# A two-layer decoder on one core: four groups written out instead of looped, and attention prologues in another order and other PSUM banks

## The chip, the cores and the metric

The kernel runs on one core of one Trainium2 chip. The metric is the device time of one execution in microseconds (us); the median of a few runs counts. Short names: PE is TensorE's matmul stream and PEld its weight loads, DVE is VectorE, ACT is ScalarE, POOL is GpSimd, SP is SyncE. PSUM has eight banks of 128x512 f32, called bank 0 to 7 here; the kernel holds all of them as one tensor `ps`.

## The reference, cut to what matters

16 sequences of 128 tokens with 128 features pass through two layers; each step ends in `x = layernorm(x + f(x))`:

```python
x = ln(x + mamba_moe_0(x))        # selective scan of 16 states, then 8 experts, 2 of them gated in
x = ln(x + attention_x(x, ctx))   # 16 heads of 8; keys and values: the 128 tokens and 77 context rows
x = ln(x + attention_f(x))        # 16 heads, 128 keys, then routed gates
x = ln(x + mamba_1(x))            # selective scan of 16 states
x = ln(x + attention_r(x, ctx))   # 16 heads with rotation, 77 context keys, masked
x = ln(x + experts_1(x))          # 8 experts, 2 of them, with a capacity over all tokens
```

Each attention is `softmax(q k^T * scale) v` per head and sequence.

## The kernel before, in words

**Groups.** The 16 sequences are four groups of four (`GROUPS = 4`, `SEQ = 4`, 512 tokens each). For each group the whole chain up to attention r is run; then a tail runs the last experts for all groups. Nothing but the order within each engine's program and semaphore counts orders the work: five programs (sync, gpsimd, tensor, scalar, vector), each with its own loop over the groups (`Fori`, lines 308, 687, 1011, 1344 and one of SP). In the loop the group number is a register, so every semaphore count that a wait compares with is worked out with register instructions. SP's loops and the two loops of the tail (over `experts(1, g)`) stand as they are in both kernels.

**Within a group** the order is: scan 0 (`mamba(0, g)`), gates, experts 0, norm 2, attention x, norm 3, attention f, its gates, norm 4, `prepare`, scan 1 (`mamba(1, g)`), norm 5, attention r. Scan 0 of the next group takes inputs that were made during this group, so PE can begin it when the last matmul of attention r (line 746, `proj_r`) is issued.

**A scan.** For each of 16 states: PE spreads a row of B over the partitions (line 436), DVE multiplies it by the step (line 1176) and scans (line 1181), POOL multiplies the result by the row of C (line 326), PE adds it up over the states (line 424). ACT makes the decays (line 915) and copies the C rows (line 903). For states 1, 5, 9 and 13 POOL does DVE's multiplication (`drive`, line 314).

**An attention** (`attend`, in each of the three programs). `scores(j, p)` writes, for sequence j and block of keys p, 32 small matmuls into banks 0 to 3. Attention x has two blocks (128 own keys, 77 of context), f and r have one. DVE takes the maximum of each head from the banks (`top`, line 1235) and splits it in two bf16 parts (`split_tops`). PE turns the maxima into rows (`turn_tops`, line 586, bank 0), ACT copies them (`copy_tops`, line 970). Then `batch` computes the transposed scores of three units at a time into banks 4 to 6 (line 599) and subtracts the maxima with another matmul (line 603), ACT takes the exponential (line 984), and `products` multiplies by the values into bank 7 (line 622). The order of the prologue on PE is

```python
for p in range(len(blocks)):
    scores(0, p)                      # for p > 0: after top(0, p - 1) has read banks 0 to 3
    stay_awake(4, 9 if p == 0 else 6) # matmuls of no use that keep the engine running
turn_tops(0)
scores(1, 0)                          # after copy_tops(0) has read bank 0
for j in range(SEQ): batch(j, (0, 1, 2)); ...
```

Ahead of attention x the query, key and value projections of the tokens go to banks 0, 1 and 3; ACT makes four masked copies of the queries (line 1026), DVE adds the biases of keys (line 1388) and values (line 1192); PE waits for all of it (`qkv_x`, `q_masked_x`) and then begins `scores(0, 0)`.

Of the kernel before, what the change touches and what calls it, by code (L numbers as in the profile page):

```python
# [20 lines left out]
ALU = mybir.AluOpType  # L21
ACT = mybir.ActivationFunctionType
# [67 lines left out]
def decoder_kernel(nc, x_t, ctx_t, params, selectors, w_in, w_out, mask, out):  # L90
    with ExitStack() as ctx:
# [112 lines left out]
        def W(name):  # L204
            a, b = COLUMN[name]
            return pw[:, a:b]
# [16 lines left out]
        def quad(r):  # L223
            return slice(32 * r, 32 * r + 32)
# [9 lines left out]
        block = ctx.enter_context(nc.Block())  # L234

        DRIVE, C_BANK = (0, 2), (6, 7)


        POOL_STATES = (1, 5, 9, 13)
# [62 lines left out]
        @block.gpsimd  # L302
        def _(pool):

            pool.wait_ge(S("rest_in"), 16)
            pool.dma_start(moe_in[:, :, :], w_in[:, 0, :, :]).then_inc(S("moe_in0"), 16)
            pool.dma_start(moe_out[:, :, :, :], w_out[:, 0, :, :, :]).then_inc(S("moe_in0"), 16)
            with pool.Fori(0, GROUPS) as g:
                for l in range(2):
                    turn = g * 2 + l  # L310

                    def drive(s):
                        pool.wait_ge(S("b_copied"), turn * len(POOL_STATES) + POOL_STATES.index(s) + 1)
                        pool.tensor_tensor(driven[:, :, :], steps,  # L314
                                           b_sb[:, :].unsqueeze(1).broadcast_to([128, HALF, TOK]),
                                           ALU.mult).then_inc(S("driven"), 1)

                    steps = dtu0 if l == 0 else dtu
                    pool.wait_ge(S("dtu0" if l == 0 else "dtu"), g + 1)
                    drive(POOL_STATES[0])  # L320
                    for n in range(NS):
                        pool.wait_ge(S("c_copied"), turn * NS + n + 1)
                        pool.wait_ge(S("scan"), turn * NS + n + 1)
                        if n >= 2:
                            pool.wait_ge(S("summed"), turn * (NS + 1) + n)
                        pool.tensor_tensor(hc[:, n % 2, :, :], hs[:, n % 2, :, :],  # L326
                                           c_sb[n % 2][:, :].unsqueeze(1).broadcast_to([128, HALF, TOK]),
                                           ALU.mult).then_inc(S("hc"), 1)
                        if n + 3 in POOL_STATES:
                            drive(n + 3)  # L330
# [3 lines left out]
        def _(pe):  # L334
            def stay_awake(bank, n):


                for _ in range(n):
                    pe.matmul(ps[:, bank, :], ident16[:, :], ident16[:, :].unsqueeze(1).broadcast_to([128, 4, L]),  # L339
                              start=True, stop=True)  # L340
# [220 lines left out]
            def attend(a, g):  # L561
# [2 lines left out]

                def scores(j, p):

                    n, at, keys = blocks[p]
                    if j or p:
                        pe.wait_ge(S("maxed"), blocks_before(a, g) + j * len(blocks) + p)
                    if j and p == 0:  # L570
                        pe.wait_ge(S("tops_copied"), nth(a, g) + j)
                    if a == "r":
                        for r in range(4):
                            pe.matmul(ps[:, r, 0:4 * CTX], ident16[:, :], mask_rows[:, :, :], start=True, stop=False)
                    for i in range(4):
                        for r in range(4):
                            mm = pe.matmul(ps[:, r, i * keys:(i + 1) * keys], qm[quad(r), i, j * L:(j + 1) * L],  # L577
                                           kt[quad(r), j, at:at + keys], start=(a != "r"),
                                           stop=(a != "r" or i == 3))
                    mm.then_inc(S("scores"), 1)  # L580

                def turn_tops(j):

                    pe.wait_ge(S("tops"), nth(a, g) + j + 1)
                    for i in range(4):
                        mm = pe.matmul(ps[:, 0, i * L:(i + 1) * L], tops[:, i, :], ident16[:, :], start=True, stop=True)
                    mm.then_inc(S("tops_turned"), 1)

                def batch(j, us):
# [49 lines left out]
                        mm = pe.transpose(ps[:, 0, j * L:(j + 1) * L], hq[:, j, :], ident)  # L639
                    mm.then_inc(S(f"back_{a}"), 1)  # L640

                for p in range(len(blocks)):
                    scores(0, p)
                    stay_awake(4, 9 if p == 0 else 6)
                turn_tops(0)
                scores(1, 0)
                for j in range(SEQ):
                    batch(j, (0, 1, 2))
                    if j:
# [34 lines left out]
            ahead_bc()  # L684
            ahead_dt(1)
            pe.wait_ge(S("sel_in"), 16)
            with pe.Fori(0, GROUPS) as g:
                mamba(0, g)
                norm(1, g, None, None, lambda: ahead_x(g + 2))
                pe.wait_ge(S("n1"), g + 1)  # L690
# [6 lines left out]
                norm(2, g, res[:, :], lambda: pe.wait_ge(S("res2"), g + 1))  # L697

                pe.wait_ge(S("n2"), g + 1)
                pe.matmul(ps[:, 0, :], W("xq"), x1[:, :], start=True, stop=True).then_inc(S("q_mm_x"), 1)  # L700
                pe.matmul(ps[:, 1, :], W("xk"), x1[:, :], start=True, stop=True).then_inc(S("k_mm_x"), 1)
                values(x1[:, :], "v_mm_x", 3, W("xv"), L)
                stay_awake(5, 6)
                pe.wait_ge(S("qkv_x"), g + 1)
                pe.wait_ge(S("q_masked_x"), g * 4 + 4)
                attend("x", g)
                norm(3, g, res[:, :], lambda: pe.wait_ge(S("head_x"), g * 2 + 2))

# [65 lines left out]
        def _(act):  # L774
# [189 lines left out]
            def attend(a, g, scale):  # L964
                units = [keys for n, at, keys in BLOCKS[a] for r in range(4)]

                def copy_tops(j):

                    act.wait_ge(S("tops_turned"), nth(a, g) + j + 1)
                    act.activation(top_rows[:, j % 2, :], ps[:, 0, :], ACT.Copy).then_inc(S("tops_copied"), 1)  # L970

                def copy_product(j):

# [34 lines left out]
            ahead_low(1)  # L1008
            ahead_exp(1)
            ahead_ln(1)  # L1010
            with act.Fori(0, GROUPS) as g:
                mamba(0, g)
                ahead_square(g + 2)
                ahead_root(g + 2)
# [8 lines left out]

                act.wait_ge(S("q_mm_x"), g + 1)
                for i in range(4):
                    act.activation(qm[:, i, :], ps[:, 0, :], ACT.Identity, bias=bqm[:, i:i + 1],
                                   scale=W("head_mask")[:, i:i + 1]).then_inc(S("q_masked_x"), 1)
                attend("x", g, DH ** -0.5)
                norm(3, g)
# [35 lines left out]
        def _(dve):  # L1065
# [162 lines left out]
            def attend(a, g, c, between=None):  # L1228
                blocks = BLOCKS[a]

                def top(j, p):

                    n, at, keys = blocks[p]
                    dve.wait_ge(S("scores"), blocks_before(a, g) + j * len(blocks) + p + 1)
                    dve.tensor_reduce(mx[:, p, :].rearrange("p (r i) -> p r i", r=4),  # L1235
                                      ps[:, 0:4, 0:4 * keys].rearrange("p r (i t) -> p r i t", i=4),
                                      AX.X, ALU.max).then_inc(S("maxed"), 1)

                def split_tops(j):
# [101 lines left out]
            ahead_correct(1, c)  # L1341
            ahead_delta(1)
            ahead_split(1, c)
            with dve.Fori(0, GROUPS) as g:
                c = Chain(dve, S("dve_order"), g * DVE_LINKS)
                mamba(0, g, c)
                ahead_guard(g + 2)
# [37 lines left out]
                norm(2, g, None, x1[:, :], "n2")  # L1385

                dve.wait_ge(S("k_mm_x"), g * 2 + 2)
                dve.tensor_scalar(kt[:, :, 0:L], seqs(ps[:, 1, :]), W("xbk"), None, ALU.add)
                dve.wait_ge(S("v_mm_x"), g * 2 + 2)
                value(3, L, 0, "xbv").then_inc(S("qkv_x"), 1)  # L1390
                attend("x", g, c)
                norm(3, g, None, x2[:, :], "n3")

# [242 lines left out]
```

## Time and profile before

| what | value |
|---|---|
| median of 3 runs | 1891.45 us (1890.18 to 1898.0) |
| the profiled execution | 1895.15 us; its span in the trace 1893.4 us |
| mean granted TensorE clock | 0.962 of full speed |
| busy: PE, DVE, ACT, POOL | 83%, 51%, 46%, 20% |
| first maximum of attention x starts, by group | 185.08, 580.31, 969.77, 1362.94 us |

A row of the timeline gives start, length in us, engine, line, operation, tiles and count, and in brackets how long the engine had been idle before and which engine and line ended the idle time. A row of the chain of waits gives start, length and what the end of the program hung on at that time; "issue" there is time in which nothing that the profile shows was waited for.

### The profile page before, as it was taken

How to read it: one execution, taken by the hardware profiler on the slowest of the kernel's cores; microseconds unless marked ns; L12 is line 12 of the kernel's file. 1: busy time of each engine (PE TensorE's matmuls, PEld its weight loads, DVE VectorE, ACT ScalarE, POOL GpSimd, SP SyncE). 2: the span in 40 equal slices, each digit the busy share in tenths (PEclk: the TensorE clock that was granted, in tenths of full speed). 3: DMA queues.
4: the chain of work that ended last, by engine and by line, in shares of the span. 5: the costliest groups of instructions: out<-in, count | busy, mean ns of one | idle time of the engine just before them, and what ended most of it. 6: DMA issues, size and time to landing. Idle time of an engine off the chain costs nothing.

```text
span 1893.4 us, 23988 instructions
## 1 busy us (share of the span) xinstructions
PE 1564.0 (83%) x8524; PEld 701.5 (37%) x8556; DVE 961.8 (51%) x1355; ACT 876.1 (46%) x1460; POOL 375.1 (20%) x166
## 2 busy tenths in 40 slices
PE   3789887797798786877987878878888788899998
PEld 1234443242344332332443423324444234444343
DVE  4943336857634349567343486594334784322222
ACT  4633435545444356454333464453343644344544
POOL 0800001805300007235000054180000270000000
PEclk8999989999999999999999989899998999899999
DMA  4000000000000000000000000000200000000000
GB/s 176 6 1 0 2 1 1 1 5 7 0 1 2 1 1 0 5 8 0 1 1 1 1 0 4 3 6 1 89 2 1 1 0 1 0 1 6 6 0 11
DMA packets 3122, 16.75 MB, mean 9 GB/s; under 512 B 465, under 2 KB 977, under 8 KB 2257
## 3 DMA queue, kind: packets, MB, share of 16 engines
q1 hardware_dynamic: 2704, 10.90, 1.6%
q0 software_dynamic: 288, 4.19, 0.5%
q8 instruction: 73, 1.20, 0.3%
q14 instruction: 57, 0.46, 0.1%
HBM read 14.05 MB, written 1.05 MB: 8 GB/s over the span
## 4 chain that ended last, share of the span: by engine, by line
PE 58%; DVE 18%; issue 9%; POOL 7%; ACT 7%; DMA 0%; another core or an unknown queue 0%; DVEq 0%; POOLq 0%; ACTq 0%; SPq 0%
PE ps L506 12%; PE ps L523 11%; POOL arena L326 6%; PE ps L599 5%; DVE arena L1181 4%; PE ps L577 4%; PE ps L622 4%; PE ps L424 3%; DVE mx L1235 3%; DVE ps L1176 2%; PE ps L603 2%; PE ps L339 1%; POOL driven L314 1%; PE ps L351 1%; PE ps L632 1%
## 5 line engine op out<-in xcount | busy, mean ns | idle before, releaser
L949 ACT ACTIVATE arena<-ps 128x512 f32<-128x512 f32 x256 | 152.2, 597 | 274.4 <-PE ps L523 274.3
L506 PE MATMUL ps<-arena,moe_out 128*128 128x512 f32 x512 | 265.4, 600 | 15.8 <-ACT arena L949 15.8
L424 PE MATMUL ps<-arena,pw 128*128 128x512 f32 x512 | 242.3, 596 | 13.0 <-POOL arena L326 12.9
L1181 DVE TENSOR_TENSOR_SCAN arena<-dA,ps 128x1024 f32<-128x1024 f32 x96 | 219.5, 2287 | 17.9 <-DVE ps L1176 16.2
L314 POOL TENSOR_TENSOR driven<-shared,b_sb 128x1024 f32<-128x1024 f32 x16 | 37.6, 2353 | 880.1 <-DVE shared L1159 880.1
L984 ACT ACTIVATE arena<-ps 128x512 f32<-128x512 f32 (+1 forms) x256 | 136.6, 593 | 147.8 <-PE ps L603 64.6
L1217 DVE TENSOR_TENSOR arena<-ps,arena 128x512 f32<-128x512 f32 x64 | 44.3, 692 | 306.7 <-ACT arena L941 266.6
L1235 DVE TENSOR_REDUCE mx<-ps 128x16 f32<-128x2048 f32 (+1 forms) x64 | 119.5, 1867 | 135.2 <-PE ps L577 135.2
L326 POOL TENSOR_TENSOR arena<-arena,sq 128x1024 f32<-128x1024 f32 x64 | 150.8, 2356 | 56.1 <-PE ps L424 31.3
L326 POOL TENSOR_TENSOR arena<-arena,rs 128x1024 f32<-128x1024 f32 x64 | 150.5, 2352 | 15.9 <-DVE arena L1181 15.0
L506 PEld LDWEIGHTS ps<-arena,moe_out 128*128 128x128 f32 x512 | 97.4, 192 | 142.7 <-issue 127.4
L424 PEld LDWEIGHTS ps<-arena,pw 128*128 128x128 f32 x512 | 95.6, 190 | 108.1 <-issue 76.3
L523 PE MATMUL ps<-x,moe_in 128*128 (+1 forms) x256 | 133.3, 605 | 0.0
L523 PE MATMUL ps<-even_result,moe_in 128*128 128x512 f32 x256 | 132.0, 600 | 0.0
L448 PE MATMUL ps<-bcs,sel 96*128 96x512 bf16 x160 | 64.6, 414 | 78.9 <-DVE ps L1176 27.9
L599 PE MATMUL ps<-shared 32*128 32x512 f32 (+1 forms) x512 | 126.4, 637 | 3.2 <-ACT arena L984 3.2
L339 PE MATMUL ps<-ident 128*128 128x512 bf16 x430 | 115.6, 403 | 0.0
L436 PE MATMUL ps<-bcs,sel 96*128 96x512 bf16 x192 | 60.3, 397 | 53.6 <-DVE arena L1181 33.0
L577 PE MATMUL ps<-shared 32*128 32x77 f32 (+1 forms) x2048 | 79.0, 294 | 20.1 <-DVE shared L1402 9.2
L915 ACT ACTIVATE dA<-rb,a_neg 128x508 f32<-128x508 f32 x96 | 63.9, 712 | 63.1 <-DVE arena L1181 57.2
L915 ACT ACTIVATE dA<-shared,a_neg 128x508 f32<-128x508 f32 x96 | 63.9, 712 | 60.6 <-DVE arena L1181 58.7
L622 PE MATMUL ps<-arena,vp 77*32 77x128 f32 (+1 forms) x2048 | 72.2, 284 | 19.6 <-ACT arena L984 19.6
(313 smaller groups left out, 2115.8 us busy)
## 6 DMA issues: line engine op xcount, KB each, us to landing
pw<-params SPq DMA_DIRECT2D x1, 2169.0 KB, 13.3
moe_in<-w_in POOLq DMA_DIRECT2D x1, 2048.0 KB, 7.9
moe_out<-w_out POOLq DMA_DIRECT2D x1, 2048.0 KB, 12.0
moe_in<-w_in SPq DMA_DIRECT2D x1, 2048.0 KB, 9.2
moe_out<-w_out SPq DMA_DIRECT2D x1, 2048.0 KB, 13.7
x_in<-x_t SPq DMA_DIRECT2D x5, 256.0 KB, 3.1
out<-even_result SPq DMA_DIRECT2D x4, 256.0 KB, 2.3
sel<-selectors SPq DMA_DIRECT2D x1, 768.0 KB, 8.7
```

Of the source, the lines that this page charges most:

```text
L326: pool.tensor_tensor(hc[:, n % 2, :, :], hs[:, n % 2, :, :], c_sb[n % 2][:, :].unsqueeze(1).broadcast_to([128, HALF, TOK]), ALU.mult).then ...
L339: pe.matmul(ps[:, bank, :], ident16[:, :], ident16[:, :].unsqueeze(1).broadcast_to([128, 4, L]), start=True, stop=True)
L424: mm = pe.matmul(ps[:, 4 + h, :], ident, seed[:, h, :] if n < 0 else hc[:, n % 2, h, :], start=(n < 0), stop=(n == NS - 1))
L506: mm = pe.matmul(ps[:, 2 + e % 2, :], moe_out[:, e, f, :], gelu[:, i % 4, :], start=(f == 0), stop=(f == SLICES - 1))
L523: pe.matmul(ps[:, i % 2, :], moe_in[:, e, f * 128:(f + 1) * 128], src, start=True, stop=True).then_inc(S("up"), 1)
L577: mm = pe.matmul(ps[:, r, i * keys:(i + 1) * keys], qm[quad(r), i, j * L:(j + 1) * L], kt[quad(r), j, at:at + keys], start=(a != "r"), sto ...
L599: pe.matmul(ps[0:keys, 4 + (k + u) % 3, :], kt[quad(r), j, at:at + keys], qm[quad(r), :, j * L:(j + 1) * L], start=True, stop=False)
L622: mm = pe.matmul(ps[quad(r), 7, i * L:(i + 1) * L], vp[0:keys, n, j, 4 * r + i, :], pt[0:keys, 4 * b + r, i * L:(i + 1) * L], start=(b == ...
L949: act.activation(gelu[:, i % 4, :], ps[:, i % 2, :], ACT.Gelu).then_inc(S("gelu"), 1)
L984: act.activation(pt[0:keys, u, :], ps[0:keys, 4 + k % 3, :], ACT.Exp, scale=scale).then_inc(S("exp"), 1)
L1181: dve.tensor_tensor_scan(hs[:, n % 2, :, :].rearrange("p h t -> p (h t)"), decays.rearrange("p h t -> p (h t)"), drive.rearrange("p h t -> ...
L1235: dve.tensor_reduce(mx[:, p, :].rearrange("p (r i) -> p r i", r=4), ps[:, 0:4, 0:4 * keys].rearrange("p r (i t) -> p r i t", i=4), AX.X, A ...
```

## The change

1. The loops over groups of POOL, PE, ACT and DVE become Python loops: four copies one behind the other, with constants for all semaphore counts of these four programs. SP's loops stay.
2. Attention x: the three projections of the tokens go to banks 4, 5 and 6. PE no longer waits for all four masked copies and the values ahead of the attention: it waits for the keys (`kt_x`, new), and within `scores(0, 0)` for each masked copy before the eight matmuls that read it. `scores(0, 1)` goes to banks 4 to 7, after a wait for the values (`qkv_x`), and no longer waits for `top(0, 0)`.
3. All attentions: the maxima of sequence 0 are turned into bank 7 (`TOP_BANK`) and `scores(1, 0)` stands ahead of `turn_tops(0)`, with a wait for `top(0, 0)` alone. DVE waits for its own `tops` ahead of `top(1, 0)`.
4. Matmuls of no use: 9 + 6 in the prologue of x become none (and 6 ahead of it become 2); 9 in f and in r become 6.

```diff
+        TOP_BANK = (7, 0, 0, 0)
 # gpsimd, tensor, scalar, vector programs:
-            with pool.Fori(0, GROUPS) as g:
+            for g in range(GROUPS):
...
 # tensor, scores(j, p):
-                    if j or p:
+                    first = 4 if j == 0 and p else 0
+                    if j == 1 and p == 0:
+                        pe.wait_ge(S("maxed"), blocks_before(a, g) + 1)
+                    elif j:
                         pe.wait_ge(S("maxed"), blocks_before(a, g) + j * len(blocks) + p)
-                    if j and p == 0:
+                    if j > 1 and p == 0:
                         pe.wait_ge(S("tops_copied"), nth(a, g) + j)
...
                     for i in range(4):
+                        if a == "x" and j == 0 and p == 0:
+                            pe.wait_ge(S("q_masked_x"), g * 4 + i + 1)
                         for r in range(4):
-                            mm = pe.matmul(ps[:, r, i * keys:(i + 1) * keys], qm[quad(r), i, j * L:(j + 1) * L],
+                            mm = pe.matmul(ps[:, first + r, i * keys:(i + 1) * keys], qm[quad(r), i, j * L:(j + 1) * L],
...
 # tensor, turn_tops(j):
-                        mm = pe.matmul(ps[:, 0, i * L:(i + 1) * L], tops[:, i, :], ident16[:, :], start=True, stop=True)
+                        mm = pe.matmul(ps[:, TOP_BANK[j], i * L:(i + 1) * L], tops[:, i, :], ident16[:, :], start=True, stop=True)
...
 # tensor, prologue of attend:
-                for p in range(len(blocks)):
-                    scores(0, p)
-                    stay_awake(4, 9 if p == 0 else 6)
+                scores(0, 0)
+                if len(blocks) == 2:
+                    pe.wait_ge(S("qkv_x"), g + 1)
+                    scores(0, 1)
+                else:
+                    stay_awake(4, 6)
+                scores(1, 0)
                 turn_tops(0)
-                scores(1, 0)
...
 # tensor, ahead of attention x:
-                pe.matmul(ps[:, 0, :], W("xq"), x1[:, :], start=True, stop=True).then_inc(S("q_mm_x"), 1)
-                pe.matmul(ps[:, 1, :], W("xk"), x1[:, :], start=True, stop=True).then_inc(S("k_mm_x"), 1)
-                values(x1[:, :], "v_mm_x", 3, W("xv"), L)
-                stay_awake(5, 6)
-                pe.wait_ge(S("qkv_x"), g + 1)
-                pe.wait_ge(S("q_masked_x"), g * 4 + 4)
+                pe.matmul(ps[:, 4, :], W("xq"), x1[:, :], start=True, stop=True).then_inc(S("q_mm_x"), 1)
+                pe.matmul(ps[:, 5, :], W("xk"), x1[:, :], start=True, stop=True).then_inc(S("k_mm_x"), 1)
+                values(x1[:, :], "v_mm_x", 6, W("xv"), L)
+                stay_awake(7, 2)
+                pe.wait_ge(S("kt_x"), g + 1)
                 attend("x", g)
...
 # vector, top(j, p):
+                    first = 4 if j == 0 and p else 0
+                    if j == 1 and p == 0:
+                        dve.wait_ge(S("tops"), nth(a, g) + 1)
...
-                                      ps[:, 0:4, 0:4 * keys].rearrange("p r (i t) -> p r i t", i=4),
+                                      ps[:, first:first + 4, 0:4 * keys].rearrange("p r (i t) -> p r i t", i=4),
...
 # vector, ahead of attention x:
-                dve.tensor_scalar(kt[:, :, 0:L], seqs(ps[:, 1, :]), W("xbk"), None, ALU.add)
+                dve.tensor_scalar(kt[:, :, 0:L], seqs(ps[:, 5, :]), W("xbk"), None, ALU.add).then_inc(S("kt_x"), 1)
```

The copies of ACT (`copy_tops`, the masked copies) and the value bias of DVE read the new banks in the same way.

## Rows read from the trace of the kernel before

**Rows 1.** The page of the kernel before: busy time by engine, and the chain's shares.

```profile
PE 1564.0 (83%) x8524; PEld 701.5 (37%) x8556; DVE 961.8 (51%) x1355; ACT 876.1 (46%) x1460; POOL 375.1 (20%) x166
...
PE 58%; DVE 18%; issue 9%; POOL 7%; ACT 7%; DMA 0%; another core or an unknown queue 0%; DVEq 0%; POOLq 0%; ACTq 0%; SPq 0%
```

**Rows 2.** Timeline at the end of group 0: start, length, engine, line, operation, idle time before.

```profile
434.86 1.12 PE L746 MATMUL ps<-shared,pw 128*128 128x512 f32 x2 [0.38 <-DVE shared L1270]
...
436.10 0.75 DVE L1484 SCALAR_TENSOR_TENSOR res<-ps,pw,even_result 128x512 f32<-128x512 f32 x1 [1.30 <-PE ps L746]
...
438.56 0.60 PE L436 MATMUL ps<-bcs,sel 96*128 96x512 bf16 x2 [2.58 <-issue]
...
439.53 1.23 DVE L1176 TENSOR_TENSOR ps<-ps,ab 128x1024 f32<-128x1024 f32 x1 [2.67 <-PE ps L436]
```

**Rows 3.** Chain of waits, at the other two group ends: start, length, what.

```profile
826.00 2.73 issue
...
1219.72 2.46 issue
```

**Rows 4.** Timeline, start of the first attention (x) of group 0.

```profile
180.91 2.78 ACT L1026 ACTIVATE shared<-ps,bqm,pw 128x512 f32<-128x512 f32 x4 [1.94 <-PE ps L700]
...
182.66 0.89 DVE L1192 TENSOR_TENSOR vp<-ps,pw 128x128 f32<-128x128 f32 x4
...
183.84 1.17 PE L577 MATMUL ps<-shared 32*128 32x128 f32 x32
...
185.08 2.29 DVE L1235 TENSOR_REDUCE mx<-ps 128x16 f32<-128x2048 f32 x1 [1.54 <-PE ps L577]
...
188.63 1.44 DVE L1235 TENSOR_REDUCE mx<-ps 128x16 f32<-128x1232 f32 x1 [1.25 <-PE ps L577]
...
191.27 0.60 ACT L970 ACTIVATE top_rows<-ps 128x512 bf16<-128x512 f32 x1 [7.58 <-PE ps L586]
...
192.98 1.06 PE L599 MATMUL ps<-shared 32*128 32x512 f32 x6
...
194.40 1.57 ACT L984 ACTIVATE arena<-ps 128x512 f32<-128x512 f32 x3 [2.53 <-remote]
...
199.12 0.40 PE L586 MATMUL ps<-ident,tops 128*128 128x128 bf16 x4 [0.74 <-DVE tops L1249]
```

**Rows 5.** Timeline, start of the second attention (f) of group 1.

```profile
647.62 2.29 DVE L1235 TENSOR_REDUCE mx<-ps 128x16 f32<-128x2048 f32 x1 [1.30 <-PE ps L577]
...
650.48 0.40 PE L586 MATMUL ps<-ident,tops 128*128 128x128 bf16 x4 [0.87 <-DVE tops L1249]
...
652.62 1.06 PE L599 MATMUL ps<-shared 32*128 32x512 f32 x6
...
655.84 0.40 PE L586 MATMUL ps<-ident,tops 128*128 128x128 bf16 x4 [1.41 <-DVE tops L1249]
...
658.95 1.94 PE L622 MATMUL ps<-arena,vp 128*32 128x128 f32 x32
```

**Rows 6.** Timeline, start of the third attention (r) of group 1.

```profile
790.21 1.44 DVE L1235 TENSOR_REDUCE mx<-ps 128x16 f32<-128x1232 f32 x1 [1.28 <-PE ps L577]
...
793.39 0.68 PE L574 MATMUL ps<-mask_rows,ident 128*128 128x308 bf16 x4 [0.78 <-ACT top_rows L970]
...
794.95 1.03 PE L599 MATMUL ps<-shared 32*77 32x512 f32 x6
```

**Rows 7.** Windows: start and end, then busy time by engine, TensorE clock, DMA.

```profile
184.00:193.00 9.00, 6.98 (x116) 4.35 (x119) 4.34 (x5) 0.60 (x1) 0.00 (x0) 1.00 0.01 2
657.00:667.00 10.00, 9.84 (x149) 6.35 (x149) 3.97 (x6) 3.86 (x7) 0.00 (x0) 0.83 0.01 2
440.00:447.00 7.00, 6.18 (x12) 2.40 (x12) 6.07 (x4) 4.02 (x8) 6.02 (x3) 0.53 0.00 0
```

**Rows 8.** Waits by line (us in total, times, longest), and one row of a scan's timeline.

```profile
DVE arena L1181 <- DVE ps L1176: 16.2, 85, 0.2
...
463.55 2.36 POOL L326 TENSOR_TENSOR arena<-arena,sq 128x1024 f32<-128x1024 f32 x1 [1.44 <-PE ps L424]
```

More of the change, by code:

```diff
@@ L686, in _ @@
             pe.wait_ge(S("sel_in"), 16)
-            with pe.Fori(0, GROUPS) as g:
+            for g in range(GROUPS):
                 mamba(0, g)
@@ L969, in copy_tops @@
                     act.wait_ge(S("tops_turned"), nth(a, g) + j + 1)
-                    act.activation(top_rows[:, j % 2, :], ps[:, 0, :], ACT.Copy).then_inc(S("tops_copied"), 1)
+                    act.activation(top_rows[:, j % 2, :], ps[:, TOP_BANK[j], :], ACT.Copy).then_inc(S("tops_copied"), 1)
                 def copy_product(j):
@@ L1010, in _ @@
             ahead_ln(1)
-            with act.Fori(0, GROUPS) as g:
+            for g in range(GROUPS):
                 mamba(0, g)
@@ L1025, in _ @@
                 for i in range(4):
-                    act.activation(qm[:, i, :], ps[:, 0, :], ACT.Identity, bias=bqm[:, i:i + 1],
+                    act.activation(qm[:, i, :], ps[:, 4, :], ACT.Identity, bias=bqm[:, i:i + 1],
                                    scale=W("head_mask")[:, i:i + 1]).then_inc(S("q_masked_x"), 1)
@@ L1343, in _ @@
             ahead_split(1, c)
-            with dve.Fori(0, GROUPS) as g:
+            for g in range(GROUPS):
                 c = Chain(dve, S("dve_order"), g * DVE_LINKS)
@@ L1387, in _ @@
                 dve.wait_ge(S("k_mm_x"), g * 2 + 2)
-                dve.tensor_scalar(kt[:, :, 0:L], seqs(ps[:, 1, :]), W("xbk"), None, ALU.add)
+                dve.tensor_scalar(kt[:, :, 0:L], seqs(ps[:, 5, :]), W("xbk"), None, ALU.add).then_inc(S("kt_x"), 1)
                 dve.wait_ge(S("v_mm_x"), g * 2 + 2)
-                value(3, L, 0, "xbv").then_inc(S("qkv_x"), 1)
+                value(6, L, 0, "xbv").then_inc(S("qkv_x"), 1)
                 attend("x", g, c)
```

## The prediction

> **What bounds the kernel now.** I read the page's busy shares and the shares of the chain of waits first [rows 1]: PE is busy 83% of the span and holds 58% of the chain, DVE 18%, POOL and ACT 7% each, and DMA none. So most of the time is PE's own work, which the change hardly touches, and the gain or loss must lie in places where PE stands and the chain runs over another engine. "issue" has 9%. The second view was the timeline where one group ends and the next begins. PE's last matmul of group 0 ends at 434.86 + 1.12 = 435.98, its next starts at 438.56, and the 2.58 us between are idle with nothing waited for; DVE ends at 436.10 + 0.75 = 436.85 and starts again at 439.53, 2.67 us idle [rows 2]. The chain has such a piece at the two other group ends, 2.73 and 2.46 us [rows 3]. The third view was the timeline of the three attention prologues [rows 4 to 6]: there the chain passes in turn through PE scores, DVE maximum, PE turn and ACT copy, one after the other, with PE idle or running useless matmuls. The stages are in series, so what a stage gives up reaches the end.
>
> **Part 1, group ends.** Without the loop's turn, PE can issue the first B row right behind line 746 at 435.98 + 0.04; the row takes 0.60 at most [rows 2], so it is there at 436.6, before DVE is free at 436.85. DVE then starts line 1176 at 436.9 instead of 439.53: 2.6 us. ACT's decays and POOL's drive stand behind the same start and move with it. The three group ends give 2.6 + 2.7 + 2.5, less some 0.05 each, = 7.8 us. Bounds: nothing, if the idle time comes from something else than the jump, and 8.1, DVE's own idle time three times over. I take 7.8, because the same idle time stands at each group end on engines that wait for nothing.
>
> The Trainium skill has two rules here. "Advanced Engine Details and Errata", section Control Flow Timing, prices an always-taken branch at about 51 ns and compare-and-branch at about 108 ns; by it three turns are worth 0.3 us, the part would all but vanish and the sum below would be 27.2. "Runtime: NRT & Kernel Launch", section Instruction fetch mechanics, says that a taken branch to a target outside the few blocks that the sequencer holds has to fetch it first, and that straight code is fetched ahead. The gaps side with the second; no run here yet shows straight code across a group end.
>
> **Part 2, prologue of x.** Before [rows 4]: masked copies end at 180.91 + 2.78 = 183.69; scores start at 183.84; first maximum 185.08 to 187.37; only then the second block's scores, so its maximum starts at 188.63 and ends at 190.07; the split of the maxima, the turn (0.40 long) and their latencies take until the ACT copy at 191.27 to 191.87; scores(1, 0); first batch at 192.98, first exponentials at 194.40; second turn at 199.12.
> After, step by step: PE waits for keys, which are ready before the value bias starts at 182.66, and runs three quarters of scores(0, 0) under the masked copies. The last quarter (1.17 / 4 = 0.29) follows 183.69, and the first maximum starts at 184.10: 0.98 earlier. It ends at 186.40. The other block's scores run meanwhile in banks 4 to 7 (values ready at 182.66 + 0.89 = 183.55), 184.05 to 185.2. The second maximum starts at once, 186.43 to 187.87. The copy starts 191.27 - 190.07 = 1.20 after it, at 189.07, and ends at 189.67. scores(1, 0) is done by 186.45 + 1.17 = 187.6 and in nobody's way. Batch 0 starts at 189.8, 3.2 before the old one. maximum(1, 0) now starts behind DVE's split, 187.87 + 0.77 = 188.64, and ends 2.29 later, at 190.93. PE comes to scores(1, 1) when batch 0 is issued; its first exponential starts 194.40 - 192.98 = 1.42 behind it and its last matmul about 1.9 behind it (my reading, between 1.42 and the third exponential's start, 2.47), so at 191.7. Then scores 1.17 and 0.07 to DVE, maximum 1.44, split and latencies 0.77: second turn at 195.15 against 199.12. That is 4.0 us, four times: 16.0. What is late next is this same chain, and from there the order is the old one, shifted. Bounds: 3.2 each (batch 0 alone, 12.8), and 4.7 each, if batch 0 doesn't hold scores(1, 1) back and they start at 191.0 (18.8). The new DVE wait on `tops` lies behind a split that DVE has to finish anyway. Behind PE's new waits on the masked copies stand the rest of scores(0, 0) and all of the prologue; they all end by 183.69, and the old wait ended there too.
>
> **Part 3, prologues of f and r.** In f [rows 5] the maximum ends at 649.91, the turn is at 650.48, batch 0 at 652.62, the second turn at 655.84. After: scores(1, 0) at 649.96 to 651.13, turn right behind, 0.40, copy 0.60, batch 0 at 652.2; second maximum 651.15 to 653.44, split 0.6, second turn behind batch 0 at 654.1: 1.7 earlier, four times 6.8. Bounds 0.4 each (batch 0 alone) and 2.3 (PE's idle 0.87 and 1.41 ahead of the two turns).
> In r [rows 6] the maximum ends at 791.65, masks and scores(1, 0) run from 793.39, batch 0 at 794.95, that is 1.56 later. After: scores from 791.70, batch 0 behind about 1.65 of scores, 0.45 of turn, 0.65 of copy and 0.1: 794.55, 0.4 earlier. PE is the bound from there, so 1.6 in all; bounds 0 and 1.2 each (the idle 0.78 and the turn).
>
> **Part 4, constants.** DVE stands 0.19 us between lines 1176 and 1181, 85 times, 16.2 in all [rows 8], since a register instruction holds the wait. With a constant it may ride on the scan itself. But in the middle of a scan run POOL is released by PE's line 424, not by DVE (1.44 idle) [rows 8], which hides it; left are about three states at the ends of each of 8 runs: 8 x 3 x 0.19 = 4.6 at most, 0 at least; I take half, 2.5, with the like waits in the splits. If the middle were not hidden it would be worth up to 16.2.
>
> **Part 5, the clock.** In the x prologue the granted clock was 1.00, PE busy 6.98 of 9 us, useless matmuls among it. In f's it was 0.83 on average, and line 622 took 1.94 us there [rows 5]; behind the group end it was 0.53 [rows 7]. The change takes the useless matmuls of x away: from 185.2 to 189.8 PE is to be busy 1.6 us of 4.6. It may fall to the lower level (1.2 GHz) there, as it did in f after pauses of 0.87 and 1.41 us. In return f and the group ends get denser. One fall costs about half of what ran slow: in f 0.17 x 2 x 10 = 3.4 us at half speed, 1.7 us lost; at the group end up to 7 us, half of it lost. I take zero: four new falls in x against some avoided in f; bounds -14 (four at 3.5) and +10.
>
> **Sum.** 7.8 + 16.0 + 6.8 + 1.6 + 2.5 + 0 = 34.7 us. The profiled execution took 1895.15 us (span 1893.4 and 1.75 around it), so 1860.45 in its terms; it lies 3.7 above the median of the runs, 1891.45. From the median: 1856.75, forecast 1857.
>
> **Rivals.**
> A. *The gap at a group end comes back as a fetch of straight code,* or the branch was never its cause. Part 1 falls away, 26.9 are left: 1865. For it: nothing in the rows but that each engine fetches in either form. Against: PE, DVE and ACT all stand there at once. 8%.
> B. *The clock falls in all four x prologues and nothing is won in f.* 34.7 less 8 to 14: 1865 to 1871. For it: rows 5 and 7. Against: x held 1.00 in spite of its own pauses. 18%.
> C. *The register waits bind the scans too.* With 8 runs of 12 own states, up to 16.2 instead of 2.5: 1843 to 1850. Against: the POOL row. 12%.
> D. *Slower than before:* the clock falls in all 12 prologues and stays low far into the attentions, for lack of useless matmuls. One attention of PE-bound work is 30 to 50 us, at half speed 15 to 25 lost. It decides above 34.7 / 12 = 2.9 us lost per prologue; with 4 it is 48 - 34.7 = 13 slower, 1905. Against: dense work brought the clock back in every stretch that I looked at. 3%.
> E. *Another wait takes over,* and the prologues give under a third (8 of 24.4): 1873. 5%.
> The forecast with its neighbours has 54%.
>
> **Range and chances.** Its own parts reach from 1848 to 1864; with C below and B above the range is 1844 to 1871. A difference under 0.5%, 9.5 us, can't be told from none. Faster 0.94, same 0.03, slower 0.03.
>
> **What would show it.** At 436 us PE's first B row directly behind line 746, without idle time. In x: first maximum less than 0.5 us behind the last masked copy, the second directly behind it, second turn 11 us behind the first maximum's start (before: 14.0). In f: second turn 6.5 us behind the first maximum (before 8.2). Between 1176 and 1181 0.03 us. TensorE clock in the x prologue at 1.00; if it reads 0.6, B or D. The forecast is wrong if the idle time at the group ends stays, or if the first product of x moves by less than 3 us against the last masked copy.

## The result, and the profile after

The changed kernel takes 1876.23 us (median of 4 runs, 1873.27 to 1877.19), the kernel before 1893.66 (4 runs, 1890.18 to 1898.0): ratio 0.9904, 95% interval 0.9882 to 0.9927. It is faster, by half of the 34.7 us forecast, and outside the range of 1844 to 1871. The profiled execution took 1876.04 us (span 1874.3) against 1895.15: 19.1 us less. All that follows is counted between profiled executions.

The page of the changed kernel, the lines that answer to [rows 1]:

```profile
PE 1559.2 (83%) x8424; PEld 694.2 (37%) x8456; DVE 960.7 (51%) x1355; ACT 874.7 (47%) x1460; POOL 374.8 (20%) x166
...
PE 59%; DVE 19%; ACT 9%; POOL 7%; issue 5%; DMA 0%; another core or an unknown queue 0%; DVEq 0%; POOLq 0%; ACTq 0%; SPq 0%
```

PE has 100 instructions less (useless matmuls, 430 to 330), yet is busy only 4.8 us less, and its share hasn't moved. The rest is read from the timeline. I took the start of ten instructions in each group (the residuals, the gates, x's first masked copy, f's query bias, f's logits, r's rotated query) and added up each stretch over the four groups, in us. "Low" is how long PE's granted clock was at its lower level, added up over windows of 2 us. A "fall", here and below, is a stretch at that level, 1.2 GHz:

| stretch, four groups | before | after | difference | low before | low after |
|---|---|---|---|---|---|
| group start and scan 0 | 289.1 | 282.5 | -6.6 | 41 | 25 |
| gates and experts | 310.3 | 310.4 | +0.1 | 3 | 3 |
| attention x | 254.6 | 254.2 | -0.4 | 0 | 48 |
| attention f | 174.6 | 159.0 | -15.6 | 31 | 10 |
| residual 4, scan 1, residual 5 | 378.2 | 378.5 | +0.3 | 31 | 31 |
| norm 5 and r's query | 38.6 | 41.9 | +3.3 | 3 | 10 |
| attention r | 168.4 | 164.0 | -4.5 | 17 | 12 |
| behind the groups | 279.6 | 283.9 | +4.3 | 17 | 27 |

The end of group 0, timeline (start, length, engine, line, operation, idle time before), answering to [rows 2]:

```profile
428.10 2.08 PE L755 MATMUL ps<-shared,pw 128*128 128x512 f32 x2 [0.39 <-DVE shared L1282]
...
429.96 1.06 PE L437 MATMUL ps<-bcs,sel 96*128 96x512 bf16 x2
...
430.28 0.75 DVE L1496 SCALAR_TENSOR_TENSOR res<-ps,pw,even_result 128x512 f32<-128x512 f32 x1 [2.24 <-PE ps L755]
...
431.13 1.23 DVE L1185 TENSOR_TENSOR ps<-ps,ab 128x1024 f32<-128x1024 f32 x1
```

PE's B row stands right behind the group's last matmul, and DVE's first product 0.85 us behind the start of the last residual's addition. In before it was 439.53 - 436.10 = 3.43.

The start of attention x in group 0, answering to [rows 4], and its windows (busy time by engine, TensorE clock, DMA), the first of them answering to [rows 7]:

```profile
181.40 2.79 ACT L1035 ACTIVATE shared<-ps,bqm,pw 128x512 f32<-128x512 f32 x4 [1.94 <-PE ps L710]
...
184.81 3.64 DVE L1247 TENSOR_REDUCE mx<-ps 128x16 f32<-128x2048 f32 x2 [0.78 <-PE ps L584]
...
189.22 0.61 PE L593 MATMUL ps<-ident,tops 128*128 128x128 bf16 x4 [0.89 <-DVE tops L1261]
...
190.51 2.08 PE L606 MATMUL ps<-shared 32*128 32x512 f32 x6 [0.69 <-ACT top_rows L979]
...
193.92 2.01 PE L584 MATMUL ps<-shared 32*128 32x77 f32 x32
...
198.90 0.59 PE L593 MATMUL ps<-ident,tops 128*128 128x128 bf16 x4
```

```profile
184.00:193.00 9.00, 5.54 (x99) 3.48 (x95) 6.57 (x7) 0.79 (x2) 0.00 (x0) 0.78 0.01 2
188.00:200.00 12.00, 10.10 (x90) 4.95 (x91) 5.40 (x9) 3.88 (x8) 0.00 (x0) 0.57 0.01 2
```

Up to the first batch the order is as worked out: the maxima stand one behind the other (3.64 us for both), the batch starts 5.70 behind the first maximum instead of 7.90. The first maximum stands 0.62 us behind the last masked copy, where 0.41 had been worked out. From the turn of the maxima on the matmuls run slow (six of the batch 2.08 us, 1.06 before; the 32 small ones of `scores(1, 1)` 2.01, 1.13 before), with the clock at 0.57 over 12 us, mostly at 1.2 GHz. The second turn comes 14.09 us behind the first maximum; before it was 14.04.

### The profile page after: what moved, and what is told of

Read it like the earlier page. It is cut to its first block, busy times and chain, and to the rows that moved or that the text cites. A ratio compares the mean times of both kernels' runs of the same rounds, so it can differ in the third digit from the quotient of the medians.

```text
span 1874.3 us, 21371 instructions
## 1 busy us (share of the span) xinstructions
PE 1559.2 (83%) x8424; PEld 694.2 (37%) x8456; DVE 960.7 (51%) x1355; ACT 874.7 (47%) x1460; POOL 374.8 (20%) x166
## 4 chain that ended last, share of the span: by engine, by line
PE 59%; DVE 19%; ACT 9%; POOL 7%; issue 5%; DMA 0%; another core or an unknown queue 0%; DVEq 0%; POOLq 0%; ACTq 0%; SPq 0%
PE ps L507 12%; PE ps L524 11%; DVE arena L1190 6%; PE ps L606 6%; POOL arena L327 6%; PE ps L425 4%; PE ps L629 4%; PE ps L584 4%; PE ps L610 3%; DVE mx L1247 2%; DVE ps L1185 2%; ACT arena L993 1%; POOL driven L315 1%; PE ps L352 1%; PE ps L639 1%
## 5 line engine op out<-in xcount | busy, mean ns | idle before, releaser
L507 PE MATMUL ps<-arena,moe_out 128*128 128x512 f32 x512 | 267.3, 604 | 15.6 <-ACT arena L958 15.6
L425 PE MATMUL ps<-arena,pw 128*128 128x512 f32 x512 | 247.3, 607 | 14.7 <-POOL arena L327 14.6
L606 PE MATMUL ps<-shared 32*128 32x512 f32 (+1 forms) x512 | 134.1, 686 | 11.5 <-ACT top_rows L979 8.2
L340 PE MATMUL ps<-ident 128*128 128x512 bf16 x330 | 87.5, 391 | 0.0
```

Source lines behind the costliest of these rows:

```text
L425: mm = pe.matmul(ps[:, 4 + h, :], ident, seed[:, h, :] if n < 0 else hc[:, n % 2, h, :], start=(n < 0), stop=(n == NS - 1))
L507: mm = pe.matmul(ps[:, 2 + e % 2, :], moe_out[:, e, f, :], gelu[:, i % 4, :], start=(f == 0), stop=(f == SLICES - 1))
L606: pe.matmul(ps[0:keys, 4 + (k + u) % 3, :], kt[quad(r), j, at:at + keys], qm[quad(r), :, j * L:(j + 1) * L], start=True, stop=False)
```

## The experiments

Times are medians, run beside the kernel before on the same chip; the kernel before gave 1895.45, 1895.38 and 1893.98 us in the three sets.

**Each half of the change alone.** Edit of the first: before, with only this, on PE, ACT, DVE and POOL:

```
-            with pe.Fori(0, GROUPS) as g:
+            for g in range(GROUPS):
```

> The kernel before with the four loops over groups written out and nothing else; all prologues as before. Theory (parts add): PE's idle 2.5 to 2.7 us at each of three group ends goes, scans keep their length because POOL and PE set their cycle, so 7 to 9 us less than before, and attention x keeps clock 1.00. Rival (register waits bind the scans): 15 to 22 us less. Rival (the clock falls somewhere else once PE starts earlier): 3 us less or nothing.

Measured: 1883.26 us, ratio 0.9934 [0.9914, 0.9954]. The second is the changed kernel with the four loops put back:

> The changed kernel with the four loops over groups put back; the prologues stay changed. Theory: the prologues bring the rest of the gain, 8 to 11 us less than before, all of it in f and r; attention x has its late maxima earlier but the clock at the lower level for some 11 us, so x takes as long as before. Rival (x is slow only in the form without loops): 20 us less or more.

Measured: 1882.26 us, 0.9926 [0.9905, 0.9948]. By medians each is worth 12 to 13 us, and together they give 17 to 19, so they don't add. The stretches show one reason: writing out alone takes 11.6 us off attention f, whose code it doesn't touch, and the prologues alone take 14.6 off the same stretch; together it is 15.6. But the profiled execution of the written-out form, 1888.23 us, lies 5 above its median and only 6.9 below before's, since norm 5 and the stretch behind the groups took 9.8 us more in it; between profiled executions 6.9 and 12.9 nearly add up to 19.1. So f is shown to overlap, and how far the totals do is not. In x neither brings much (-0.9, -1.5).

**The clock in x.** Edit: the changed kernel and 11 useless matmuls in x's prologue.

```
                 if len(blocks) == 2:
                     pe.wait_ge(S("qkv_x"), g + 1)
+                    stay_awake(7, 5)
                     scores(0, 1)
...
                 scores(1, 0)
+                if len(blocks) == 2:
+                    pe.wait_ge(S("maxed"), blocks_before(a, g) + 2)
+                    stay_awake(4, 3)
                 turn_tops(0)
+                if len(blocks) == 2:
+                    stay_awake(4, 3)
```

> The changed kernel with 11 matmuls of no use back in the prologue of x, where PE stands: 5 into bank 7 ahead of scores(0, 1), 3 into bank 4 behind scores(1, 0) once the maximum of the second block has read the bank, 3 behind the turn of the maxima. Theory (x lost its gain to the clock alone): clock 1.00 through x, x 3.5 to 4 us shorter in each group, 12 to 16 us less than the changed kernel, about 1862. Rival (another wait took over in x): within 3 us of the changed kernel. A third outcome: the clock still falls and the 11 matmuls cost time, 0 to 4 us more.

Measured: 1859.45 us, 0.9804 [0.9782, 0.9825]: 16.8 below the changed kernel, and the fastest median of all kernels run (one other, below, can't be told from it). Its timeline and windows in group 0:

```profile
187.47 3.69 DVE L1253 TENSOR_REDUCE mx<-ps 128x16 f32<-128x2048 f32 x2 [0.78 <-PE ps L584]
...
193.00 1.13 PE L606 MATMUL ps<-shared 32*128 32x512 f32 x6
...
194.82 1.13 PE L584 MATMUL ps<-shared 32*128 32x77 f32 x32
...
198.47 0.40 PE L593 MATMUL ps<-ident,tops 128*128 128x128 bf16 x4 [0.47 <-DVE tops L1267]
```

```profile
188.00:200.00 12.00, 10.76 (x164) 5.98 (x165) 8.10 (x10) 4.22 (x8) 0.00 (x0) 1.00 0.01 2
```

The same order of work, 1.13 us where it was 2.08 and 2.01, and the second turn 11.00 us behind the first maximum: the forecast's number (10.76 in the other three groups). Attention x falls from 254.2 to 238.3 us, and no other stretch moves by more than 4.2. The profiled executions are 14.8 us apart.

**Did before have its clock from its useless matmuls?** Edit: the written-out form of before, without the 9 and 6 in x.

```
-                    stay_awake(4, 9 if p == 0 else 6)
+                    if len(blocks) == 1:
+                        stay_awake(4, 9)
```

> The fully unrolled form of before, with x's old prologue, but without its useless matmuls (9 and 6 behind the two score blocks); one part taken away. If it was these that held x's clock at 1.00 in before, the clock falls in all four x prologues, 8 to 13 us each at the lower level, and stage x grows from 253.8 to 265 or 272, total 1895 to 1901. Rival, the old order of the prologue (scores of one block only behind the maximum of the other) holds the clock by itself and the new order drops it: stage x stays at 254, total 1883.

Measured: 1896.71 us, 1.0016 [0.9985, 1.0047], 13.4 above the same with them, though its ten runs spread from 1889.22 to 1912.69; attention x 268.0 against 253.7, with the clock down in all four groups. Group 0, window and timeline:

```profile
183.00:200.00 17.00, 11.55 (x136) 7.17 (x134) 8.27 (x11) 4.28 (x8) 0.00 (x0) 0.69 0.01 1
```

```profile
192.91 0.61 PE L586 MATMUL ps<-ident,tops 128*128 128x128 bf16 x4 [2.26 <-DVE tops L1250]
...
194.30 2.09 PE L577 MATMUL ps<-shared 32*128 32x128 f32 x32 [0.78 <-ACT top_rows L971]
```

So the old order does not hold the clock either; the useless matmuls did, and the change took them out.

**How many it takes.** Edit: only the first five of the eleven.

> The changed kernel with only the first 5 of the 11 useless matmuls in x's prologue (between scores(0, 0) and scores(0, 1)), so that PE stays idle between scores(1, 0) and the first batch but for the turn, about 1.6 us. If the total idle time decides, the clock still falls in most groups: stage x 245 to 254, total 1868 to 1876. Rival, a few useless matmuls anywhere do: stage x 238, total 1860.

Measured: 1865.99 us, 0.9868 [0.9848, 0.9889], with a wide spread (1858.54 to 1869.98). The profiled execution was the fastest of the six, 1858.54. In it x took 245.5 us, half of the gain: group 0 held 1.00, the others fell.

```profile
188.00:200.00 12.00, 9.73 (x152) 5.09 (x145) 5.76 (x9) 5.29 (x10) 0.00 (x0) 1.00 0.01 2
572.00:584.00 12.00, 12.00 (x155) 6.55 (x153) 3.98 (x5) 5.10 (x10) 0.00 (x0) 0.73 0.00 1
```

The upper row is group 0, the lower group 1. The time of x and the fall in most groups are what the first theory said, but the total idle time can't be all that decides: the same instructions in the same order hold the clock in one group and lose it in another.

**Why attention f won more than its order gives.** In group 1 of the written-out form of before, all starts of f's prologue agree with before to 0.03 us up to the rounding ahead of the second turn. (In groups 0, 2 and 3 before has an earlier fall of 3.4 us in the prologue, and they can't be laid side by side like this.) That rounding and the turn come 0.10 earlier (its wait stood in a register instruction of DVE before, which is gone), with 1.30 us of idle time ahead instead of 1.41 [rows 5], and then the clock stays up. Timeline and window, written-out form, group 1:

```profile
653.31 0.40 PE L586 MATMUL ps<-ident,tops 128*128 128x128 bf16 x4 [1.30 <-DVE tops L1249]
...
655.01 1.17 PE L577 MATMUL ps<-shared 32*128 32x128 f32 x32
```

```profile
654.00:664.00 10.00, 9.84 (x156) 5.67 (x155) 5.06 (x6) 4.79 (x9) 0.00 (x0) 1.00 0.01 3
```

First test: that form with the loop kept on DVE alone (`with dve.Fori(0, GROUPS) as g:`).

> The kernel before with the four group loops written out on PE, ACT and POOL, but kept on DVE. Against the fully unrolled form of before (1883.3 us) it tells two things. Group ends: if each engine pays for its own turn, DVE stays idle some 2.6 us between line 746's residual and line 1176 at the three group ends, as in before, and about 7.8 us come back; if it was PE's turn (the B row) that DVE waited for, they don't come back. Attention f: in the unrolled form its prologue has the same starts as in before to 0.03 us up to the second turn, but DVE's register instruction is gone ahead of that turn's rounding (1.30 instead of 1.41 us of PE idle), and the clock held 1.00 in all four groups where it fell in all four before. Theory idle decides: with DVE's loop the 1.41 is back and the clock falls again in f, stage f 174 us, total 1900 to 1903. Rival, where the fall lands depends on all that PE did before and not on this 0.1 us: f somewhere between 163 and 175 with a different picture in each group, total 1889 to 1900. The scans turn back to intervals of 3.60 and 2.65 us if DVE's own register waits set them (1 to 2 us less in all).

Measured: 1897.23 us, 1.0008 [0.9991, 1.0024], a total in the rival's range; attention f 175.2 us, as in before and as the theory had it. The same place in f, group 1, and then its group end:

```profile
654.47 0.40 PE L586 MATMUL ps<-ident,tops 128*128 128x128 bf16 x4 [1.40 <-DVE tops L1249]
...
656.66 2.09 PE L577 MATMUL ps<-shared 32*128 32x128 f32 x32
```

```profile
434.33 0.75 DVE L1484 SCALAR_TENSOR_TENSOR res<-ps,pw,even_result 128x512 f32<-128x512 f32 x1 [1.30 <-PE ps L746]
...
434.90 0.60 ACT L899 ACTIVATE b_sb<-ps 128x512 f32<-128x512 f32 x1 [1.68 <-PE ps L448]
...
435.64 2.34 POOL L314 TENSOR_TENSOR driven<-ab,b_sb 128x1024 f32<-128x1024 f32 x1 [56.26 <-ACT b_sb L899]
...
437.69 1.23 DVE L1176 TENSOR_TENSOR ps<-ps,ab 128x1024 f32<-128x1024 f32 x1 [2.60 <-issue]
```

The group end settles something of its own: ACT and POOL go on at once, and DVE stands 2.60 us with nothing to wait for. The turn of DVE's own loop is enough for that; from the last residual to the first product it is 3.36, 3.30 and 3.39 us at the three group ends.

Second test: before, with f's pauses filled. Edit, and in the second kernel five more ahead of the second turn:

```
-                    stay_awake(4, 9 if p == 0 else 6)
+                    stay_awake(4, 12 if a == "f" else 9 if p == 0 else 6)
...
+                        if a == "f" and j == 0:
+                            stay_awake(7, 5)
                         if j + 1 < SEQ:
                             turn_tops(j + 1)
```

> The kernel before, loops and all, with one thing added: in f's prologue 12 useless matmuls instead of 9 behind the first scores, so that PE's 0.87 us of idle time ahead of the first turn is mostly filled. Theory: f's gain in the changed kernel beyond the forecast was the clock, which stayed at 1.00 for want of idle time; then stage f, 174.6 us in before with falls in all four groups, comes near the 163.0 of the unrolled form with the same prologue, total 1884 to 1890. Rival: f's gain is in the order of the work, or the fall hangs on the 1.41 us ahead of the second turn: f stays at 173 to 176, total 1893 to 1896.

> The same with 5 more useless matmuls ahead of f's second turn, where PE was idle 1.41 us. If the second pause is what lets the clock fall (it falls right behind it in before), f is at 163 here and not in the run with the first pause filled alone: 1884 against 1895. If the first is enough, both are at 1884. Rival as above: f at 173 to 176 in both. If PE's queue is held up by the matmuls, up to 0.3 us a group more.

Measured: first pause alone 1892.90 us, 0.9997 [0.9977, 1.0016], f 176.6; both 1889.82 us, 0.9974 [0.9960, 0.9989], f 165.9. In group 1 of the second:

```profile
652.72 0.40 PE L586 MATMUL ps<-ident,tops 128*128 128x128 bf16 x4 [0.33 <-DVE tops L1251]
...
654.42 1.17 PE L577 MATMUL ps<-shared 32*128 32x128 f32 x32
```

It is the pause ahead of the second turn that most of f's time hangs on. Granted clock in the 10 us from f's second turn, groups 0 to 3:

| kernel | PE idle ahead of it, us | clock |
|---|---|---|
| before | 1.41 | 0.66 0.83 0.83 0.66 |
| DVE's loop kept | 1.40 to 1.41 | 0.66 0.66 0.66 1.00 |
| first pause filled | 1.41 | 1.00 0.66 0.66 0.66 |
| written out, old prologues | 1.30 | 1.00 1.00 1.00 1.00 |
| the same, x without useless matmuls | 1.30, none in group 1 | 0.66 0.98 1.00 0.66 |
| both pauses filled | 0.33 | 1.00 1.00 1.00 1.00 |
| changed kernel | none | 1.00 1.00 0.97 1.00 |

With 1.4 us the clock fell in 10 of 12 cases, with 1.3 in 2 of 7, with 0.33 or none in none of 9 (0.97 and 0.98 are ends of falls that began earlier). The tenth of a microsecond doesn't decide alone: the form without x's useless matmuls has 1.30 in three groups and fell in two. The table holds only falls behind the second turn. Another of 3.4 us stands ahead of it in three of the four groups of before and of the changed kernel, and in two with both pauses filled. In the changed kernel it costs 0.5 to 1.3 us a group (39.7 to 40.5 us against 39.2).

**What writing out is worth when the clock is held.** Edit: the kernel with the 11 useless matmuls in x (called the awake one from here) with the four loops put back.

> All new prologues and the 11 useless matmuls in x, but with the four group loops put back. Against the same with the groups written out (1859.5 us) it gives what writing out is worth once the prologues hold the clock by themselves. By the gaps at the three group ends (3.43 us from the last residual to DVE's first product against 0.67) it is 8.2 us, part of it given back by the scans' starts: 1865 to 1868. Rival, the 10 to 12 us that writing out alone brought in f hold here too, because they are not the clock's: 1876 or more.

Measured: 1867.21 us, 0.9865 [0.9844, 0.9886]. By medians that is 7.8 above the written-out one, the size of part 1 of the forecast; between profiled executions it is 4.9. At the three group ends the written-out one saves 8.6 us, and its eight scans, each from its first to its last, are 4.4 us longer together, by falls of the clock. Attention f takes 158.6 us here, with loops.

**POOL's waits.** Edit, in the changed kernel:

```
-                        pool.wait_ge(S("c_copied"), turn * NS + n + 1)
-                        pool.wait_ge(S("scan"), turn * NS + n + 1)
                         if n >= 2:
                             pool.wait_ge(S("summed"), turn * (NS + 1) + n)
+                        pool.wait_ge(S("c_copied"), turn * NS + n + 1)
+                        pool.wait_ge(S("scan"), turn * NS + n + 1)
```

> The changed kernel with POOL's three waits ahead of its product in another order: the wait on PE's sum first, then copy and scan. The first wait rides on the instruction, the others stand in front of it. Theory (the scan's cycle grew from 13.46 to 13.58 us because the wait on the sum, the late one, no longer rides on the product): cycle 13.42 to 13.50, 24 cycles of it, 2 to 4 us less than the changed kernel. Rival (the cycle grew through something else): cycle stays 13.58 and the time too.

> The changed kernel with both mendings: 11 useless matmuls in x's prologue, and POOL's wait on summed placed ahead of its waits on the C row's copy and the scan. If the two are independent, the gains add: 1859.5 less 3 to 7 is 1852 to 1857, own intervals 3.45 and driven ones 3.15 instead of 3.24. Rival, the 7 us that POOL's order brought in the changed kernel were a matter of where the clock happened to fall (the scans' cycle explains only 32 x 0.09 = 2.9 us): 1856 to 1860.

Measured: 1868.83 us in the changed kernel (0.9859 [0.9839, 0.9878]), 7.4 below it, but 1859.97 us (0.9817 [0.9797, 0.9837]) in the awake one, which is no gain. What it does to the scans is clear and small: the driven interval goes from 3.24 to 3.15 us. The profiled execution of the first, 1874.7 us, lay 6 above its other three and shows only 1.3 us of gain, so it can't tell where the 7.4 came from; that they are the clock's is argued, not shown.

**The other pause in the scan.** Edit: the kernel just named, and in scan 1, behind the first C row, where PE idles 5.9 us:

```
                 row(0)
+                if l == 1:
+                    stay_awake(7, 20)
```

> The same with 20 more useless matmuls (128x512 bf16, some 4.3 us warm) in scan 1's start behind the first C row, where PE stands idle for 5.9 us in each group and the clock falls to 0.50 for 8 to 10 us. If that fall costs time, scan 1's first states lose their 3.7 and 4.6 us intervals and the kernel is 1.5 to 4 us faster than without them. Rival, POOL and DVE set the time there and the clock doesn't matter, or the matmuls run cold, last 8 us and hold up the first B and C rows: the same or 1 to 8 us slower.

Measured: 1868.12 us, 0.9857 [0.9810, 0.9904], 1856.98 to 1874.68. That is 8 slower by medians, but the two intervals overlap; between profiled executions it is 5.6, and it is for neither reason given. The matmuls ran warm and held nobody up; the clock fell later:

```profile
310.66 4.48 PE L340 MATMUL ps<-ident 128*128 128x512 bf16 x20
...
323.40 3.25 PE L425 MATMUL ps<-arena,pw 128*128 128x512 f32 x4
...
326.73 2.35 POOL L327 TENSOR_TENSOR arena<-arena,sq 128x1024 f32<-128x1024 f32 x1 [3.01 <-PE ps L425]
...
333.83 2.29 DVE L1198 TENSOR_TENSOR_SCAN arena<-ps,driven 128x1024 f32<-128x1024 f32 x1 [2.33 <-POOL arena L327]
```

Four matmuls of line 425 took 3.25 us instead of 1.88; POOL waited 3.01 for them, and the next driven scan 2.33 for POOL. That interval was 4.61 or 4.62 us in all four groups, against 2.74 to 3.16 in the kernel without the 20. The fall moved from a place that could bear it to one that couldn't, and norm 5 behind it was at the lower level too (43.98 us against 38.67).

## Why the prediction was wrong, step by step

**Part 1, group ends: right.** From the last residual's start to DVE's product it is 0.85, 0.67 and 0.66 us against 3.43, 3.53 and 3.43: 8.2 saved, 7.8 forecast. So a turn cost 2.6 to 2.9 us. The rule of the Trainium skill ("Advanced Engine Details and Errata", Control Flow Timing: 51 ns for a taken branch, 108 ns for compare-and-branch) is not what these turns cost; the rule on fetching a far target ("Runtime: NRT & Kernel Launch", Instruction fetch mechanics) agrees with gaps that vanish in straight code; that a fetch is what fills them no run shows. Rival A falls. Some 2 us came back in scan 0 behind it, by falls of the clock: from first to last scan it took 51.2 and 51.5 us in groups 1 and 2 against 50.4 and 50.2.

**Part 2, prologue of x: the steps right, the sum lost.** Second turn 11.00 us behind the first maximum at full clock, as forecast, 14.09 without; -16.3 us in attention x at full clock against 16.0 forecast, -0.4 without. The bounds of 3.2 and 4.7 us each were bounds on the order alone.

**Part 3.** At clock 1.00 attention f takes 40.7 us in the old order and 39.2 in the new, 1.6 each (1.7 forecast); the second turn is 6.5 behind the maximum, as said. The changed kernel, timeline of group 0, where the clock was 1.00, answering to [rows 5]:

```profile
252.27 2.29 DVE L1247 TENSOR_REDUCE mx<-ps 128x16 f32<-128x2048 f32 x1 [1.29 <-PE ps L584]
...
255.72 0.40 PE L593 MATMUL ps<-ident,tops 128*128 128x128 bf16 x4
...
256.81 1.13 PE L606 MATMUL ps<-shared 32*128 32x512 f32 x6 [0.69 <-ACT top_rows L979]
...
258.78 0.40 PE L593 MATMUL ps<-ident,tops 128*128 128x128 bf16 x4
```

In r it is 40.2 against 39.8, 0.4 each, as forecast; in group 1 the batch stands 4.27 us behind the maximum (785.94 against 781.67), before 4.74 [rows 6]. The rest of the two stretches, some 9 and 3 us, is the clock.

```profile
781.67 1.44 DVE L1247 TENSOR_REDUCE mx<-ps 128x16 f32<-128x1232 f32 x1 [1.28 <-PE ps L584]
...
785.94 1.09 PE L606 MATMUL ps<-shared 32*77 32x512 f32 x6 [0.69 <-ACT top_rows L979]
```

**Part 4, constants: right that POOL hides the middle, wrong that the ends gain.** DVE's 0.19 us is gone [rows 8], and an own state takes 3.45 us instead of 3.60. But the driven state takes 3.24 instead of 2.65, because POOL sets the cycle: four states 13.59 against 13.45. With the loop kept on DVE alone the own state takes 3.60 and the driven one 2.73, a cycle of 13.53, so 0.08 of the growth comes without any change of DVE's. The changed kernel, page (the scan: count, then busy us, mean ns, idle us before) and timeline of a scan:

```profile
L1190 DVE TENSOR_TENSOR_SCAN arena<-dA,ps 128x1024 f32<-128x1024 f32 x96 | 219.5, 2287 | 3.7 <-ACT ps L924 0.3
```

```profile
454.00 1.88 PE L425 MATMUL ps<-arena,pw 128*128 128x512 f32 x4
...
456.05 2.36 POOL L327 TENSOR_TENSOR arena<-arena,sq 128x1024 f32<-128x1024 f32 x1 [1.69 <-PE ps L425]
...
463.16 2.29 DVE L1190 TENSOR_TENSOR_SCAN arena<-ps,driven 128x1024 f32<-128x1024 f32 x1 [0.95 <-POOL arena L327]
```

POOL starts 0.17 us behind PE's last add-up (454.00 + 1.88) where it started 0.09 behind before: its wait on `summed` came to stand in an instruction of its own. With that wait put first it is 13.50. An undisturbed run of 16 states took 49.82 us against 49.74, so this part gave nothing, where 2.5 was counted. Rival C falls.

**Part 5, the clock: this is the step that failed.** It named the place and the reason, PE busy 1.6 of 4.6 us without the useless matmuls, and then set the term to zero by weighing four falls against others avoided. Three things were off. A fall in x was priced at 3.5 us at most, from the window at a group end; the falls lasted 10 to 14 us and cost (254.2 - 238.3) / 4 = 4.0 each. It was given a chance of 18% although the 15 useless matmuls stood in x's prologue with the clock at 1.00 over them, and f, with 9, had 0.83. And the gain on the other side was not worked out by place. The price of a fall in f, 1.7 us, came from group 1 alone, the lightest of the four: over the four groups f stood 31 us at the lower level and lost 174.6 - 163.0 = 11.6 us against the written-out form, where it ran at full clock. Of that the change gave back 9, and in r it gave 3; norm 5 (+3.3) and the stretch behind the groups (+4.3, the same instructions at a mean clock of 0.95 instead of 0.97) took 7.6 that no step had. Line 749's first rows in norm 5 show it, changed kernel, group 0, 2.08 us where it was 1.12:

```profile
383.96 2.08 PE L749 MATMUL ps<-even_result,pw 128*128 128x512 f32 x2 [0.26 <-DVE even_result L1087]
```

Two of the prediction's own signs had come: the clock in the x prologue read 0.57, and x's first product moved by 0.5 us against the last masked copy (15.2 us behind it instead of 15.7), not by 3.

From 34.7: x lost 15.6, constants and scan 1 2.8, group start and scan 0 1.2, norm 5 and the tail 7.6, gates and experts 0.1; f gave 8.8 more, r 2.9. That leaves 19.1. With the clock held in x the medians differ from before by 36.0 us, 1.3 from the forecast sum; part of that is luck, since norm 5 and the scans moved as well.

Of the rivals B was right on what happens in x, and wrong that f gains nothing; its 1865 to 1871 missed as well. D's premise is refuted: every fall in x was over within 14 us. E, another wait, is refuted by the 11.00 us at full clock.

## What to carry to other kernels

Useless matmuls in a prologue are part of its timing: before a reordering takes them out, sum what PE will be busy in each pause, price a fall from a row of its own length, and keep them in as an edit of their own. Where the granted clock moves with changes elsewhere, judge an edit by its own stretch at equal clock and not by the total: here the prologues of the three attentions and the three group ends came within 0.6 us of their terms at equal clock, and the total was off by 16. Straight code across a group end saved 2.6 to 2.9 us from the residual to the next product.

## What the runs showed of the hardware

The granted clock fell to 1.2 GHz after pauses of 1.3 to 1.4 us in f in some groups and not in others, with the same instructions and the same gaps; so something besides these gaps has a part in it, and no run here shows what. Taking a fall away can move it: with the least time at the lower level in the groups of all kernels read (75 us, against 113 for the same without them and 126 for before), the profiled execution of the kernel with 20 more useless matmuls in the scan was 5.6 us slower than without. What counted there was whether the slow matmuls stood on the path. A wait that stands in an instruction of its own costs POOL about 0.09 us at each product, and DVE's register instruction 0.16 at each scan.
